# Second block of a Perceiver layer in 32x32 tiles, its output product in halves, all queries turned ahead of the tiles

## The edit

Logits: four row groups of TensorE (r) and four column groups (n) take products of 32x32; the squared norms come from one more product of halfneg with sqT, the squares of q2T that ScalarE writes beside it. They fill 128 columns of each of banks 0 to 3, in place of one bank of two. Attention takes the 32x32 blocks of the softmax as they come from VectorE, in two parts of two groups each; a half of the last tile's output product stands behind each part. q2bd, dq, pbd, sq and qsq go, and with them the Pool's and ScalarE's copies. `turn_q2` of tiles 4 to 7 stands ahead of the loop. VectorE adds block 2's output three tiles behind, and the statistics of tiles 5 to 7 come later.

```diff
 def logits2(i):
-    pe.wait_ge(dq_made, i + 1)
-    pe.wait_ge(q2bd_made, i + 1)
-    if i >= 2:
-        pe.wait_ge(l2_made, i - 1)
-    L = bank[i % 2]
-    pe.matmul(L[:], halfneg[:], dq[:, i % 2].rearrange("p h s -> p (h s)"), start=True, stop=False, ...)
+    pe.wait_ge(q2_made, 4 * (i // 4) + 4)
+    pe.wait_ge(sq_made, 4 * (i // 4) + 4)
+    if i >= 1:
+        pe.wait_ge(l2_made, i)
+    pe.sem_inc(passed, 1)
+    for n in range(4):
+        ...
+        for r in range(HG):
+            rows = slice(r * HD, (r + 1) * HD)
+            pe.matmul(bank[r][out_rows, 0:P].rearrange("p (g s) -> p g s", g=G), halfneg[rows, rows],
+                      sqT[rows, :, cols], start=True, stop=False, skip_group_check=True)
     for g in range(G):
         for n in range(4):
-            ins = pe.matmul(L[n * Q32:(n + 1) * Q32, g * P:(g + 1) * P], q2T[:, g, i * P + n * Q32:...],
-                            q2bd[:, i % 2, g, n].rearrange("p h s -> p (h s)"), start=False, stop=g == G - 1, ...)
+            for r in range(HG):
+                ins = pe.matmul(bank[r][out_rows, g * Q32:(g + 1) * Q32], q2T[rows, g, cols],
+                                q2T[rows, g, cols], start=False, stop=g == G - 1, skip_group_check=True)
-def attend2(i):
-    pe.wait_ge(pbd_made, i + 1)
+def attend2(i, part):
+    if part == 0:
+        pe.wait_ge(p2T_made, i + 1)
+        ...
+            pe.wait_ge(z_moved, 2 * i)
+    else:
+        pe.wait_ge(z_filled, 2 * i + 1)
+    for g in range(G):
+        for r in range(HG):
+            for n in (2 * part, 2 * part + 1):
+                ins = pe.matmul(bank[4 + n % 2][r * HD:(r + 1) * HD, part * P + g * Q32:part * P + (g + 1) * Q32],
+                                q2n[rows, i, h * HD:(h + 1) * HD], p2T[rows, i % 2, r * G + g, :], ...)
-def project2(i):
+def project2(i, part):
+    for g in (2 * part, 2 * part + 1):
+        ins = pe.matmul(bank[Y_BANK[i % 2]][:], zT[:, i % 2, g, :], w2[:, g, :], start=g == 0, stop=g == G - 1)
 ...
 queries2(1, (0,))
 pe.wait_ge(x2t_lo, 8)
+logits2(0)
 for i in range(4):
     turn_q2(i)
-queries2(1, (1,))
-logits2(0)
+queries2(1, (1, 2))
 logits2(1)
-queries2(1, (2, 3))
+queries2(1, (3,))
+for i in range(4, NT):
+    turn_q2(i)
 for i in range(NT):
-    attend2(i)
-    if i < 4:
-        turn_q2(4 + i)
+    for part in range(2):
+        attend2(i, part)
+        if i:
+            project2(i - 1, part)
     if i + 2 < NT:
         logits2(i + 2)
-    if i < NT - 1:
-        project2(i)
 ...
 def q2_out(half, groups):
     ...
+        act.activation(sqT[:, g, cols], bank[5 + n % 2][:], ACT.Square).then_inc(sq_made, 1)
         act.copy(q2T[:, g, cols], bank[5 + n % 2][:]).then_inc(q2_made, 1)
 def z_out(i):
-    act.wait_ge(z_filled, i + 1)
-    if i >= 1:
-        act.wait_ge(y_filled, i)
-    act.copy(zT[:].rearrange("p g c -> p (g c)"), bank[2][:]).then_inc(z_moved, 1)
+    act.wait_ge(z_filled, 2 * i + 2)
+    if i >= 2:
+        act.wait_ge(y_filled, i - 1)
+    for j in range(2):
+        act.copy(zT[:, i % 2]...[:, j], bank[4 + j][:, 0:2 * P]...).then_inc(z_moved, 1)
-def pbd_out(i):
-    ...
-    for n in range(4):
-        ins = act.copy(pbd[rows, :, n, :], p2T[rows, :, :])
```

More of the change, by code:

```diff
@@ L72, in sem @@
             return keep.enter_context(nc.semaphore(name))
-        bank = [keep.enter_context(nc.psum_tensor(f"bank{i}", [P, BANK], F32)) for i in range(8)]
+        banks = keep.enter_context(nc.psum_tensor("banks", [P, 8, BANK], F32))
+        bank = [banks[:, i, :] for i in range(8)]
         R = Region(base)
@@ L150, in perceiver_kernel @@
         w2 = R.put("w2", [P, G, D])
-        pbd = Region(a_at).put("pbd", [P, H, 4, Q32])
         R = Region(b_at, c_at - b_at)
@@ L154, in perceiver_kernel @@
         xh_first = R.put("xh_first", [P, 4, D])
-        sq = R.put("sq", [P, 2, D])
         xn2_hi = Region(v_at, o_at - v_at).put("xn2_hi", [P, 2, DC, BANK], F32R)
@@ L159, in perceiver_kernel @@
         q2n = Region(p_at, m_at - p_at).put("q2n", [P, NT, D])
-        q2bd = Region(m_at, q_at - m_at).put("q2bd", [P, 2, G, 4, HG, Q32])
+        sqT = Region(m_at, q_at - m_at).put("sqT", [P, G, TOK])
         R = Region(o_at, kt_at - o_at)
-        lg2, e2, p2, p2T = (R.put(n, [P, H, Q32]) for n in ("lg2", "e2", "p2", "p2T"))
-        dq = R.put("dq", [P, 2, H, Q32])
-        zT = R.put("zT", [P, G, P])
+        lg2, e2, p2 = (R.put(n, [P, H, Q32]) for n in ("lg2", "e2", "p2"))
+        p2T = R.put("p2T", [P, 2, H, Q32])
+        zT = R.put("zT", [P, 2, G, P])
         R = Region(small_at)
-        qsq = R.put("qsq", [P, NT, H])
         m2, s2, rs2 = (R.put(n, [P, H]) for n in ("m2", "s2", "rs2"))
@@ L192, in perceiver_kernel @@
         d_in = [sem(f"d_in{i}") for i in range(2)]
-        const_made, zero_made, passed, pool_step = (
-            sem(n) for n in ("const_made", "zero_made", "passed", "pool_step"))
+        const_made, passed, pool_step = (
+            sem(n) for n in ("const_made", "passed", "pool_step"))
         wk_hi, wk_lo, c0_hi, c0_lo, wv_hi, wv_lo, wq_lo = (
@@ L221, in perceiver_kernel @@
         qn_filled, qn_made = sem("qn_filled"), sem("qn_made")
-        dq_made, l_filled, e2_made, p2T_made, pbd_made = (
-            sem(n) for n in ("dq_made", "l_filled", "e2_made", "p2T_made", "pbd_made"))
-        q2bd_zero = sem("q2bd_zero")
+        sq_made, l_filled, e2_made, p2T_made = (sem(n) for n in ("sq_made", "l_filled", "e2_made", "p2T_made"))
         l2_made = sem("l2_made")
-        q2bd_made = sem("q2bd_made")
-        sq_read = sem("sq_read")
         z_filled, z_moved = sem("z_filled"), sem("z_moved")
@@ L239, in perceiver_kernel @@
         Q_BANK = ((4, 5, 6, 7), (0, 1, 2, 3))
-        QN_BANK = (4, 7, 4, 7, 6, 7, 6, 7)
+        QN_BANK = (4, 7, 4, 7, 4, 7, 4, 7)
+        Y_BANK = (6, 7)
         X2_BANK = (0, 1, 4, 7)
-        X3_BANK = ((5, 6, 7, 0), (2, 0, 2, 0))
+        X3_BANK = ((0, 1, 3, 4), (2, 0, 2, 0))
         GATE_BANK = (2, 0)
@@ L439, in _ @@
                 pool.tensor_tensor(xres[:, i, :], xres[:, i, :], ob_bc[:], ALU.add).then_inc(xb_made, 1)
[L440 to L448, removed]
+            pool.wait_ge(xh_made, 2 * NT)
+            pool.wait_ge(bc_in, 32)
             for i in range(NT):
-                pool.wait_ge(q2_made, 4 * (i // 4) + 4)
                 if i >= 1:
-                    pool.wait_ge(dq_made, i)
-                if i >= 2:
[L454 to L470, removed]
+                    pool.wait_ge(p2T_made, i)
+                pool.tensor_tensor(xres[:, i, :], xres[:, i, :], ob_bc[:], ALU.add).then_inc(xb_made, 1)
         @block.tensor
@@ L718, in logits2 @@
             def logits2(i):
-                pe.wait_ge(dq_made, i + 1)
-                pe.wait_ge(q2bd_made, i + 1)
-                if i >= 2:
-                    pe.wait_ge(l2_made, i - 1)
-                L = bank[i % 2]
-                pe.matmul(L[:], halfneg[:], dq[:, i % 2].rearrange("p h s -> p (h s)"), start=True, stop=False,
-                          skip_group_check=True)
+                pe.wait_ge(q2_made, 4 * (i // 4) + 4)
+                pe.wait_ge(sq_made, 4 * (i // 4) + 4)
@@ new lines, in logits2 @@
+                if i >= 1:
+                    pe.wait_ge(l2_made, i)
+                pe.sem_inc(passed, 1)
+                for n in range(4):
+                    cols = slice(i * P + n * Q32, i * P + (n + 1) * Q32)
+                    out_rows = slice(n * Q32, (n + 1) * Q32)
+                    for r in range(HG):
+                        rows = slice(r * HD, (r + 1) * HD)
+                        pe.matmul(bank[r][out_rows, 0:P].rearrange("p (g s) -> p g s", g=G), halfneg[rows, rows],
+                                  sqT[rows, :, cols], start=True, stop=False, skip_group_check=True)
@@ L726, in logits2 @@
                 for g in range(G):
                     for n in range(4):
[L728 to L731, removed]
-                ins.then_inc(l_filled, 1)
-            def attend2(i):
-                pe.wait_ge(pbd_made, i + 1)
-                if i >= 1:
[L737 to L742, removed]
-                ins.then_inc(z_filled, 1)
@@ new lines, in logits2 @@
+                        for r in range(HG):
+                            rows = slice(r * HD, (r + 1) * HD)
+                            ins = pe.matmul(bank[r][out_rows, g * Q32:(g + 1) * Q32], q2T[rows, g, cols],
+                                            q2T[rows, g, cols], start=False, stop=g == G - 1, skip_group_check=True)
+                ins.then_inc(l_filled, 1)
+            def attend2(i, part):
+                if part == 0:
+                    pe.wait_ge(p2T_made, i + 1)
+                    if i == 0:
+                        pe.wait_ge(qn_made, NT)
+                        pe.wait_ge(q2_made, 8)
+                    else:
+                        pe.wait_ge(z_moved, 2 * i)
+                else:
+                    pe.wait_ge(z_filled, 2 * i + 1)
+                pe.sem_inc(passed, 1)
+                for g in range(G):
```

(92 more changed lines are left out.)

## What the kernel has to compute

```python
x = x + cross_attention(layernorm(x), ctx)
x = x + attn(layernorm(x))
x = x + ffn(layernorm(x))

def attn(x):
    q = einsum('tbm,mhd->tbhd', x, q_weight)
    q_sq = einsum('tbhd,tbhd->tbh', q, q)
    dist = q_sq[:, None] + q_sq[None, :] - 2.0 * einsum('tbhd,sbhd->tsbh', q, q)
    w = softmax(-dist / sqrt(32), axis=1)
    A = einsum('mhd,nhd->hmn', q_weight, q_weight) / sqrt(32)
    PXA = einsum('tsbh,sbhm->tbhm', w, einsum('tbm,hmn->tbhn', x, A))
    return einsum('tbhm,mhd->tbhd', PXA, v_weight).reshape(...) @ out_w.T + out_b
```

## Baseline

| | before |
|---|---|
| time, median of 3 | 754.6 us (753.36 to 754.62) |
| profiled execution, its time | 755.01 us |
| its span | 753.0 us |
| mean granted clock of TensorE | 0.997 |
| TensorE busy | 731.1 us, 97% |
| VectorE / ScalarE / Pool busy | 409.5 / 327.0 / 246.8 us |
| share of the chain on TensorE | 94% |

### Its profile

How to read it: one execution, slowest core, us unless ns; L and a number is a source line. 1 busy time by engine, 2 the same in 40 slices (tenths; PEclk the granted TensorE clock), 3 DMA queues, 4 the chain that set the end, 5 groups by cost and what they waited for, 6 DMA issues and landing times.

```text
span 753.0 us, 17504 instructions
## 1 busy us (share of the span) xinstructions
PE 731.1 (97%) x7017; PEld 556.1 (74%) x7017; DVE 409.5 (54%) x832; ACT 327.0 (43%) x641; POOL 246.8 (33%) x195
## 2 busy tenths in 40 slices
PE   8999999999999999999999999799999999999996
PEld 7887687777787787788778778545765467888885
DVE  5725455445445436445445545638277886657554
ACT  5436145235235335325425523501556655445452
POOL 2622551451452353254155156300487000000000
PEclk9999999999999999999999999999999999999999
DMA  8440211220220220220221133000020025455431
GB/s 335 140 168 5 92 37 57 92 71 20 91 76 16 91 91 0 91 91 9 81 91 31 59 146 141 16 1 1 1 85 1 2 86 152 132 152 189 142 124 57
DMA packets 17957, 61.44 MB, mean 82 GB/s; under 512 B 2176, under 2 KB 4864, under 8 KB 14848
## 3 DMA queue, kind: packets, MB, share of 16 engines
q1 hardware_dynamic: 17200, 58.81, 23.1%
q10 hardware_dynamic: 720, 2.10, 0.7%
HBM read 58.80 MB, written 2.10 MB: 81 GB/s over the span
## 4 chain that ended last, share of the span: by engine, by line
PE 94%; DVE 2%; ACT 2%; issue 1%; POOL 0%; DVEq 0%; POOLq 0%; ACTq 0%
PE bank L476 69%; PE bank L692 4%; PE bank L526 4%; PE bank L752 3%; PE bank L515 3%; PE bank L545 2%; PE bank L538 1%; PE bank L740 1%; PE bank L728 1%; PE bank L724 1%; PE bank L595 1%; ACT pbd L1002 1%; PE bank L656 1%; PE bank L627 0%; PE bank L662 0%
## 5 line engine op out<-in xcount | busy, mean ns | idle before, releaser
L476 PE MATMUL bank<-wvT,ctxT 128*128 128x512 f32 x768 | 188.1, 397 | 2.8 <-issue 2.8
L476 PE MATMUL bank<-ctxT,wkT 128*128 128x512 f32 x768 | 184.0, 395 | 0.0
L476 PEld LDWEIGHTS bank<-ctxT,wkT 128*128 128x128 f32 x768 | 141.9, 188 | 41.3 <-issue 12.4
L476 PEld LDWEIGHTS bank<-wvT,ctxT 128*128 128x128 f32 x768 | 140.6, 188 | 32.1 <-issue 3.7
L412 POOL TENSOR_TENSOR biasmask<-relbias,maskf 128x1028 f32<-128x1028 f32 x32 | 70.2, 2221 | 128.6 <-DVE ptdiag L1195 127.3
L870 ACT COPY V<-bank 128x512 f32<-128x512 f32 x64 | 37.6, 587 | 167.5 <-PE bank L476 167.3
L1174 DVE TENSOR_TENSOR Pn<-bank,biasmask 128x257 f32<-128x257 f32 x128 | 45.5, 419 | 98.1 <-PE bank L515 98.1
L476 PE MATMUL bank<-xn3T,wT 128*128 128x512 f32 x384 | 93.8, 396 | 1.4 <-DVE wT L1305 0.9
L476 PEld LDWEIGHTS bank<-xn3T,wT 128*128 128x128 f32 x384 | 71.8, 188 | 20.0 <-DVE wT L1305 1.7
L384 POOL TENSOR_TENSOR ctxT<-ctxs,ctxT 128x2048 fp32r<-128x2048 f32 x15 | 69.3, 4620 | 9.6 <-ACT qT L904 9.6
L865 ACT ACTIVATE kT<-bank,biases 128x512 f32<-128x512 f32 x64 | 44.0, 689 | 58.8 <-PE bank L515 31.2
(11 more groups left out here) (147 smaller groups left out, 922.4 us busy)
## 6 DMA issues: line engine op xcount, KB each, us to landing
ctxs<-in_ctx SPq DMA_DIRECT2D x15, 1024.0 KB, 4.8
w_int<-in_ffn_w SPq DMA_DIRECT2D x24, 512.0 KB, 3.7
w_scan<-in_ffn_w SPq DMA_DIRECT2D x16, 576.0 KB, 3.7
w_int<-in_ffn_w SPq DMA_DIRECT2D x24, 256.0 KB, 2.6
xres<-in_x_bt SPq DMA_DIRECT2D x2, 1024.0 KB, 12.2
xres<-in_x_tb SPq DMA_DIRECT2D x1, 2048.0 KB, 8.7
masku<-in_mask SPq DMA_DIRECT2D x16, 64.2 KB, 4.1
wk_s<-in_wk SPq DMA_DIRECT2D x4, 256.0 KB, 5.3
```

What stands on the lines that cost most here:

```text
L476: ins = pe.matmul(dst, lhs(a), rhs(b), start=first and n == 0, stop=last and n == len(passes) - 1)
```

## Timing with the edit

The edit cost 3.2% of the run time.

| | before | after |
|---|---|---|
| time, median | 754.26 us (753.36 to 754.62) | 778.57 us (775.59 to 780.67) |
| ratio, 95% interval | | 1.0321 (1.0286 to 1.0357) |
| profiled execution: time, span | 755.01, 753.0 us | 780.67, 778.9 us |
| mean granted clock of TensorE | 0.997 | 0.978 |
| records of instructions | 17,504 | 20,962 |

The kernel got slower by 24 us, far outside the range of the forecast. The last two lines of the table place it: the whole difference of the spans, 25.9 us, arises before the feed-forward, 2.8 us ahead of the attention loop and 23.1 us within it.

The account below looks back on a forecast made before the run. TensorE was taken to bound the second block. Its terms, -0.7 + 3.0 - 2.4 - 1.2 in the loop and -1.2 + 3.5 ahead of it, summed to +1.0: no clear change, 755.5 us, range 750.5 to 761.5.

Parts of the forecast that it names:

- The other engines fit inside TensorE's period: Second block's loop: TensorE runs its products back to back and the other engines fit inside, so its pieces are summed.
- the 0.15 us for filling: Second block: some 0.15 us added to the small products' pace, giving logits 1.75 us and attention 1.45.
- a loss of 2.3 us (-1.2 + 3.5): Ahead of the loop: first logits fill a ScalarE wait, -1.2; square, copies and turns after the last query product, +3.5.
- 1.3 us shorter (-0.7 + 3.0 - 2.4 - 1.2): Second block's loop: six logits -0.7, eight attentions +3.0, four turns leaving -2.4, the last attention's wait for pbd -1.2.
- about 10 ns a record: Pace for the second block's small products, from 32-column products in the trace: 2.6 us for 256 records.
- The way to the slower side, 14 ns a record and 763 us: Second block: small products each with their own weight load, about 4 us more each for logits and attention; slower 0.40.

## Looking back

### Why the prediction was wrong

It forecast no clear change, 755.5 us (750.5 to 761.5), and 778.6 was measured, slower by 3.2%.

**The other engines fit inside TensorE's period: this held.** In the loop TensorE waited for no other engine. That its own products set the period did not hold (below). Their sizes did: logits in 32x32 tiles take 1.64 us (1.75 forecast; the 0.15 us for filling in it doesn't show), the two attention parts about 1.4 to 1.5 (1.45 forecast). An attention before took 1.01 us in five of its eight steps, where the forecast counts 1.08 for all; that is 0.3 us on the loop.

**Ahead of the loop a loss of 2.3 us (-1.2 + 3.5) was forecast; it was 2.8.** The first attention began at 556.72 in place of 553.96 us. As forecast, nothing hides ScalarE's square and copy (1.1 us), the four turns and the last copy behind the last query product. They took 4.4 us (4.2 forecast), where TensorE had been idle for 0.3 (0.7 forecast).

**The loop should have stayed as long as its products: this step failed.** The loop was to be 1.3 us shorter (-0.7 + 3.0 - 2.4 - 1.2) and was 23.1 longer. The forecast took "about 10 ns a record" from small products of the first block (300 to 350 us) and summed 160 and 128 records at that pace as though the next instruction were always there. For the rows it read this was so: they stand in a loop of the program, and from 225 to 454 us the queue that brings these instructions (q8) moved nothing. In the second block it isn't so. The changed step has 592 TensorE instructions, 256 come in one packet of 16 KB, and in a row such blocks follow each other no faster than about 3.5 us, while small products use one up in 1.6 to 2.0 us. The products then stop in mid-run after 254 and 255 instructions, and go on 2.4 us after the next packet has started. These gaps are 14.8 us in the loop. The Trainium skill, page "Runtime: NRT & Kernel Launch", section "Instruction fetch mechanics", says that instructions come in 16 KiB blocks of 256, the next brought in while the current one runs, and that crossing from one to the next is mostly hidden. The first part agrees with this trace; that it is hidden holds for the second block of the kernel before, whose loop shows no such gap with 4 packets in 56 us, and not for the changed one, with 17 in 73 us. The kernel before could have warned: where a row of its small products runs outside a loop, at 487.85 us, it stops for 1.92 us in mid-run.

**The clock was not in the sum at all.** In the loop the granted clock fell to 0.50 (1.2 GHz) after the gaps, from 561.3 to 568.7 us and in parts of what followed; the output products were busy for 38.7 us in place of 29.5. A half takes 1.91 us at full clock; the fourteen halves in the loop's chain took 34.1 us, 7.4 more than at that pace, and these are the clock's. With large products put between the small ones the clock was 1.00 from 570.5 us to the end of the loop, so it goes with the gaps.

**The way to the slower side, 14 ns a record and 763 us, was another mechanism.** At full clock the records did not get slower (1.64 us for 160); they stopped coming.

The main cause is thus the supply of instructions to TensorE: some 15 us of gaps, and some 7 us of slower clock in their train, of 24. With three quarters of the logits products left out (192 of 592 instructions a step, 6.4 us of work) the time fell by 22.7 us, to 755.9, and the gaps to 3.7. With 31.0 us of large products put between the small ones, and all small ones kept, it rose by only 12.8, to 791.4, and the gaps were gone behind the first. With the same instructions in an evener order it stayed at 777.8, with one packet per 3.7 us: there the loop goes about as fast as its instructions come, which is read from that count and not tested further. What the loop did save, four turns that moved ahead of it (2.4 us) and the waits for pbd and zT (2.1), was lost in that.

Open: why the first gap is the longest (3.43 us). The block before it began at 549.0 us, 254 records earlier, but the packet that ended the gap started only at 558.9, 9.9 us later and not about 1. The feed-forward weights are loaded from 554.4 to 561.3 us, and whether they delay the packet wasn't tried. Nor was the second block written as a loop of the program, whose instructions, like those of the first block's loop, might not have to be brought in again.

### What to carry to other kernels

Cost a row of small products twice, by their work on the array and by their instructions: each record is one instruction, with its weight load two, and here 256 of them needed about 3.5 us. Where a stretch has less work than that per 256 instructions, fewer and wider products can win, as here, even if most of what they multiply is zero; large products between small ones hide the supply only if the whole step has the time. A pace read from small products is good for the surroundings it was read in: here they were a loop of the program, in which no instructions were brought in.

### What the runs showed of the hardware

- In the two runs that were followed, the packet for the next block of 256 instructions started about 1 us after TensorE had begun the block before it, and the products resumed 2.4 to 2.5 us after that start. So the supply seems to look one block ahead there, no further. The packet at the first gap came 9.9 us after the block before it had begun; why is open.
- At all eight gaps of over 0.5 us in the changed kernel's loop, and at one of 1.92 us in the kernel before, small products went on 2.3 to 2.5 us after a packet of instructions had started.
- A loop of the program with 674 + 673 = 1,347 TensorE products and weight loads in one iteration (226.8 to 281.4 us) ran from 225 to 454 us without a packet on q8.
- Small products between large ones keep a quick pace: sixteen f32 products of 32x32x32 between large ones take 0.27 us in the chain, 17 ns each.
- An output product cut in halves and set between attention parts took 2 x 1.91 us at full clock, in quarters 4 x 1.06, in one piece 3.63: each cut cost about 0.2 us.
